# Latent maxima subtracted by GpSimd, and the relu's bias by products of one row, in an eight-core four-block kernel

## The chip, the cores and the metric

The kernel runs on one Trainium2 chip. Each of its 8 cores handles one sequence of 512 tokens by 128 features on its own; no data passes between cores. The time is the device time of the slowest core, in microseconds (us). A core has five engines with a queue of instructions each: TensorE (PE, matrix products; its weight loads are listed as PEld), VectorE (DVE), ScalarE (ACT), GpSimd (POOL) and SyncE (SP, here only DMA issues). An engine works through its queue in order, and waits between engines are semaphores. Products accumulate in PSUM, eight banks of 512 float32 numbers per partition; everything else is in SBUF, 128 partitions wide.

## The reference, cut to what matters

```python
x = x + layernorm(L0_attn(layernorm(x)))
x = x + layernorm(L0_ffn(layernorm(x)))      # ternary weights, relu
x = x + layernorm(L1_attn(layernorm(x)))
x = x + layernorm(L1_ffn(layernorm(x)))      # 8 experts, top 2

# L0_attn: 16 local heads of width 8 (window 128), and 4 latent heads over 64 pooled tokens:
lscores = einsum('bhsd,bhld->bhsl', rq, rk) * lscale
lscores = where(lat_allowed, lscores, NEG)
lattn   = softmax(lscores)                   # max, subtract, exp, sum, divide
lattn   = where(any allowed, lattn, 0)
lat_out = einsum('bhsl,bhld->bhsd', lattn, rv)
remote  = lat_out @ rout_w + rout_b
mixed   = gate * local + (1 - gate) * remote

# L0_ffn:
h   = relu(x @ quantize(W1).T + b1)          # [512, 128] -> [512, 512]
out = h @ quantize(W2).T + b2
```

## The kernel before

The 512 tokens lie as four tiles of 128. Each engine's program is written out by hand in one order; nothing is scheduled by a tool. Many operands are kept as a bfloat16 high part plus a bfloat16 low part, so a "split" writes the rounded value, and a second operation writes what the rounding left out.

**Layer 0 attention.** A loop over the 16 heads (`for h in range(H)`, on PE, DVE and ACT alike) works in groups of 4. For head h, TensorE makes the scores of the columns (`cols0`), ScalarE their exponential (line 600), and TensorE the values (`values0`) some heads later. Between them TensorE makes scores by rows for the next group (`rows0`), VectorE takes their row maxima (`max0`, lines 1454 and 1459, into `mxb`), TensorE turns the maxima (`turn_max0`, line 866), and ScalarE copies them, negated (`copy_max0`, line 568), for the column scores of that group. Row scores use PSUM banks 0 and 1; the turned values of a group (`turn_values0`, line 952) use bank 1 or 0 too, so the row scores of the last group wait until VectorE has copied the first turned group (`take_group`, line 1545, semaphore `o0_taken`).

The latent softmax is threaded into the same loop and lives in one tile `lp` of 128 x 1024 (tile name `region` in the profile): masked scores (`latent_in`, h = 4), maxima and subtraction (`latent_maxima`, h = 5, lines 1505 to 1508), exponential on ScalarE (line 619, h = 6), sums (`latent_sums`, h = 7, lines 1513 to 1515), the product with their reciprocals on GpSimd (line 433), turns of the weights on TensorE (`turn_latents`, line 962, heads 9 and 10), and products.

GpSimd also splits the large weights: `split_chunk(k)` (line 373) subtracts the high part from a float32 piece of 128 x 1024 that SyncE loads into one of two slots. Piece k + 1 is requested once split k - 1 is done (semaphore `split`). Three pieces are split inside layer 0, the next twelve only after the projections of layer 1.

**Layer 0 network.** After the attention's layer normalisation (`add_block`, `norm_rows`), TensorE turns the normalised rows (`turn_rows(1)`, line 807), ScalarE copies them as the high part, VectorE makes the low part (`low_xnT`, line 1424), and eight products of 512 columns fill PSUM banks 1 to 4. ScalarE adds `b1` and rectifies into float32 `h0f` (line 634), VectorE casts (line 1613) and subtracts (line 1615), and TensorE multiplies high and low part with the second weights into bank 5, which already holds `b2` by `bias_rows`. `keep_clock_up(n, ...)` are n products whose result nobody reads, put where TensorE would rest.

## Time and profile before

| | us |
|---|---|
| median of 3 runs (lowest, highest) | 290.06 (289.67, 290.14) |
| the profiled execution | 290.33 |
| its span, on core 7, the slowest (cores: 285.7 to 288.5) | 288.5 |
| PE busy, share of the span | 245.6, 85% |
| DVE busy | 217.7, 75% |
| ACT busy | 176.8, 61% |
| POOL busy | 159.3, 55% |

The span runs from the first to the last instruction of a core; the rest of the execution's time lies around it. In the timeline view a row is one instruction, or several alike merged into one (x4), with its start, its duration, engine, line and tiles; square brackets hold how long the engine had been idle before it, and whose result ended that. A row of several parts that overlap has the duration of the whole. PE is busy in 85% of the span, but the layer 0 stages, up to 97 us, are chains through all four engines, and there a wait shows in the brackets.

### The profile page before, as it was taken

What the parts mean: (1) busy time and instruction counts of PE and PEld (TensorE: products, weight loads), DVE (VectorE), ACT (ScalarE), POOL (GpSimd) and SP (SyncE); (2) the same over time, 40 slices, a digit from 0 to 9 for tenths busy, and PEclk for the clock granted to TensorE, in tenths of its full rate; (3) what the DMA queues carried; (4) which work ended last, traced back from release to release, by engine and by line L of the source; (5) the groups of instructions that cost most, each with busy time, mean ns of one, the idle gap of its engine ahead of it and who ended that gap; (6) DMA issues with size and microseconds to landing.
All of it is one profiled execution on the core that took longest, in us unless ns stands there. A gap on an engine that the chain in (4) does not pass through costs nothing. (4 is left out here: it accounts for less than half of the span.)

```text
span 288.5 us, 7244 instructions; the slowest of 8 cores (285.7 to 288.5 us)
## 1 busy us (share of the span) xinstructions
PE 245.6 (85%) x2834; PEld 180.7 (63%) x2834; DVE 217.7 (75%) x567; ACT 176.8 (61%) x334; POOL 159.3 (55%) x146
## 2 busy tenths in 40 slices
PE   7798767999987777789978878988999999999982
PEld 2345545675434444567747557766898787999981
DVE  5596697538568699999998998665957964768653
ACT  2568924463331574999968776756646578666660
POOL 3244458940000295789999395776505565567562
PEclk9999995999999999999999999999999999999998
DMA  6999844044000000000000005666100000000000
GB/s 156 219 172 167 242 130 144 3 73 75 1 0 2 0 0 3 0 3 3 2 0 2 2 0 151 178 180 160 69 3 2 2 0 3 3 0 13 11 0 18
DMA packets 7489, 15.84 MB, mean 55 GB/s; under 512 B 2048, under 2 KB 4256, under 8 KB 7200
## 3 DMA queue, kind: packets, MB, share of 16 engines
q1 hardware_dynamic: 6320, 10.95, 13.4%
q0 software_dynamic: 432, 3.93, 8.3%
q10 hardware_dynamic: 704, 0.50, 0.8%
q8 instruction: 22, 0.36, 0.5%
q14 instruction: 11, 0.09, 0.1%
HBM read 19.05 MB, written 0.26 MB: 67 GB/s over the span
## 5 line engine op out<-in xcount | busy, mean ns | idle before, releaser
L796 PE MATMUL ps<-region 64*128 64x256 bf16 (+7 forms) x524 | 52.4, 266 | 11.5 <-DVE mxw L1678 6.4
L503 POOL TENSOR_TENSOR region<-stage,region 128x512 bf16<-128x512 f32 x32 | 37.2, 1166 | 36.2 <-ACT region L772 36.0
L796 PE MATMUL ps<-xh,gu_b 128*128 128x256 bf16 x384 | 48.1, 273 | 0.8 <-DVE stage L1887 0.6
L796 PE MATMUL ps<-masks_b,ident_b 128*128 128x128 bf16 (+2 forms) x261 | 43.5, 286 | 5.7 <-DVE mv L1382 2.7
L796 PEld LDWEIGHTS ps<-region 64*128 64x128 bf16 (+3 forms) x524 | 28.9, 98 | 25.5 <-DVE mxw L1678 9.0
L1887 DVE TENSOR_TENSOR stage<-region,ps 128x256 f32<-128x256 f32 x64 | 26.4, 418 | 19.4 <-ACT region L778 18.6
L796 PEld LDWEIGHTS ps<-xh,gu_b 128*128 128x128 bf16 x384 | 36.0, 98 | 5.9 <-DVE stage L1887 2.4
L796 PEld LDWEIGHTS ps<-masks_b,ident_b 128*128 128x128 bf16 x261 | 19.9, 99 | 25.9 <-issue 12.3
L778 ACT ACTIVATE region<-ps 128x256 f32<-128x256 f32 x64 | 24.3, 386 | 16.6 <-PE ps L796 16.3
L1678 DVE TENSOR_REDUCE mxw<-ps 128x2 bf16<-128x512 f32 (+3 forms) x32 | 25.7, 824 | 4.4 <-PE ps L796 4.1
L796 PE MATMUL ps<-down_b,region 128*128 128x128 bf16 x384 | 26.5, 219 | 1.6 <-POOL region L503 1.6
L456 POOL TENSOR_TENSOR stage<-gu_b,csq 128x256 f32<-128x256 f32 x16 | 12.0, 751 | 27.8 <-ACT gu_b L650 27.7
L796 PEld LDWEIGHTS ps<-down_b,region 128*128 128x128 bf16 x384 | 23.8, 98 | 2.9 <-POOL region L503 2.2
L772 ACT CAST region<-stage 128x512 bf16<-128x512 f32 x32 | 19.7, 616 | 5.3 <-DVE stage L1887 5.1
L695 ACT ACTIVATE region<-ps 128x768 bf16<-128x768 f32 (+1 forms) x18 | 15.9, 884 | 10.3 <-PE ps L796 10.2
L796 PE MATMUL ps<-wqkv_b,xh 128*128 128x256 bf16 x144 | 19.4, 273 | 3.0 <-DVE gu_b L1632 1.7
L1459 DVE CUSTOM_DVE_ANT_0 ps<-ps,masks_b 128x256 f32<-128x256 f32 x48 | 19.0, 456 | 3.4 <-PE ps L796 3.4
L1685 DVE TENSOR_TENSOR region<-ps,region 128x768 bf16<-128x768 f32 (+1 forms) x18 | 18.7, 1039 | 3.5 <-ACT ps L696 3.4
L696 ACT ACTIVATE ps<-ps 128x768 f32<-128x768 f32 (+1 forms) x24 | 21.3, 886 | 0.0
L477 POOL TENSOR_TENSOR gu_b<-gu_b,rinv 128x512 f32<-128x512 f32 x16 | 16.7, 1041 | 8.0 <-issue 5.4
L796 PEld LDWEIGHTS ps<-wqkv_b,xh 128*128 128x128 bf16 x144 | 12.7, 98 | 6.6 <-DVE gu_b L1632 2.7
L394 POOL TENSOR_SCALAR region<-region,c_small 128x512 bf16<-128x512 bf16 x6 | 9.3, 1564 | 12.8 <-ACT region L543 12.8
(225 smaller groups left out, 517.1 us busy)
## 6 DMA issues: line engine op xcount, KB each, us to landing
gu_b<-in_gu POOLq DMA_DIRECT2D x1, 2048.0 KB, 23.2
first_w<-in_gu SPq DMA_DIRECT2D x4, 512.0 KB, 3.8
stage<-in_gu SPq DMA_DIRECT2D x4, 512.0 KB, 3.7
stage<-in_wqkv SPq DMA_DIRECT2D x2, 512.0 KB, 13.5
first_w<-in_down SPq DMA_DIRECT2D x2, 512.0 KB, 4.0
stage<-in_down SPq DMA_DIRECT2D x2, 512.0 KB, 4.5
down_b<-in_down POOLq DMA_DIRECT2D x1, 1024.0 KB, 9.8
wqkv_b<-in_wqkv POOLq DMA_DIRECT2D x1, 768.0 KB, 10.4
```

Source lines behind the costliest of these rows:

```text
L456: pool.tensor_tensor(dst[:, :, :, 0:mid], src[:, :, :, mid:HD1], sines(0, mid), ALU.mult)
L477: pool.tensor_tensor(zn[p % 2][a].rearrange("p (k d) -> p k d", d=HD1), rot1[a].rearrange("p (k d) -> p k d", d=HD1), rinv[:, a, :].unsque ...
L503: pool.tensor_tensor(h1[:, m % 4, 1, :], h1f[:, m % 4, :], h1[:, m % 4, 0, :], ALU.subtract)\
L695: act.activation(dst, src, ACT.Exp, scale=SCALE1).then_inc(e1, 1)
L696: act.activation(src, src, ACT.Exp, scale=SCALE1).then_inc(e1, 1)
L772: act.copy(h1[:, n % 4, 0, :], h1f[:, n % 4, :]).then_inc(h1_hi, 1)
L778: act.activation(gact[:, k % RING, :], ps[:, k % RING, 0:256], ACT.Gelu).then_inc(gelu_done, 1)
L796: return pe.matmul(o, l, r, start=start, stop=stop, skip_group_check=True)
L1459: last = dve.tensor_tensor_reduce(scores, scores, mask_rows, 1.0, NEG, ALU.add, ALU.max, mxb[:, g, qb, 2 * half + hh:2 * half + hh + 1])
L1678: last = dve.tensor_reduce(dst[:, :, 0:1], ps[:, 4:6, col:col + (qb + 1) * P], X, ALU.max)
L1685: dve.tensor_tensor(q[:, 1], ps[:, slot1(i):slot1(i) + 2, 0:w], q[:, 0], ALU.subtract).then_inc(lo1, 1)
L1887: dve.tensor_tensor(h1f[:, n % 4, 256 * part:256 * part + 256], gact[:, k % RING, :], ps[:, k % RING, 256:512], ALU.mult).then_inc(h1_read ...
```

## The change

There are two edits and some things that follow from them.

*Latent maxima.* VectorE still reduces and clamps the maxima, but the subtraction of 128 x 1024 goes to GpSimd, ahead of the splits of pieces 0 and 1; the split of piece 2 goes behind GpSimd's product with the sums. ScalarE's exponential of the latent scores goes from behind head 6 to behind the copy of the maxima at head 7.

*Relu.* `b1` is loaded as one row of 512 numbers and enters PSUM by four products of one row (`bias_columns`) ahead of the layer normalisation's end; the hidden tiles move from banks 1 to 4 to banks 7, 2, 3, 4. ScalarE rectifies straight into the bfloat16 high part, and VectorE makes the low part in one operation, max(PSUM, 0) minus the high part; the float32 tile, the cast and the semaphore `h_ready` go. Fifteen of the products that nobody reads go: twelve around the normalisation, three ahead of the second layer; three more go between its tiles.

```diff
             mask_keys(3)
+            pool.wait_ge(lmx_ready, 1)
+            pool.tensor_tensor(lpf, lpf, lat_bc(lmx), ALU.subtract).then_inc(ls_ready, 1)
             split_chunk(0)
             split_chunk(1)
-            split_chunk(2)
             pool.wait_ge(lsum_ready, 1)
             pool.tensor_tensor(lpf, lpf, lat_bc(lsum), ALU.mult).then_inc(lp_ready, 1)
+            split_chunk(2)
...
                     copy_max0(h // G0 + 1)
+                if h == 7:
+                    act.wait_ge(ls_ready, 1)
+                    act.activation(lp, lp, ACT.Exp, scale=SCALEL).then_inc(lexp, 1)
...
                 if h == 6:
                     take_values0(0)
-                    act.wait_ge(ls_ready, 1)
-                    act.activation(lp, lp, ACT.Exp, scale=SCALEL).then_inc(lexp, 1)
...
-                act.activation(h0f[:, f, :], bank(1 + f), ACT.Relu, bias=c["b1"][:, f:f + 1]).then_inc(h_ready, 1)
+                act.activation(h0[:, 0, f, :], bank(h_bank(f)), ACT.Relu).then_inc(h0_hi, 1)
...
+            def bias_columns(f):
+
+                mm(rows_of(h_bank(f)), b1_row[:, f * P:(f + 1) * P], onesf[0:1, :].unsqueeze(1).to_broadcast([1, T, P]),
+                   stop=False)
...
-                for n, k in ((norm, 8), (norm + 1, 4)):
+                for n, k in ((norm, 8 * (norm > 1)), (norm + 1, 4 * (norm > 1))):
...
             bias_rows(5, c["b2"])
+            pe.wait_ge(loaded["mlp"], all_of["mlp"])
+            for f in range(FC):
+                bias_columns(f)
             keep_clock_through(1)
...
-            keep_clock_up(4, 6, ident_b, masks_b[:, 0:512])
+            keep_clock_up(1, 6, ident_b, masks_b[:, 0:512])
...
-                    keep_clock_up(2, 6, ident_b, masks_b[:, 0:256])
+                    keep_clock_up(1, 6, ident_b, masks_b[:, 0:256])
...
                 step(dve.tensor_reduce(lmx[:, :, :], lp, X, ALU.max))
-                step(dve.tensor_scalar(lmx[:, :, :], lmx[:, :, :], -CLAMP, None, ALU.max))
-                rows = lp.rearrange("p t h l -> p (t h) l")
-                dve.tensor_tensor(rows, rows, lmx[:, :, :].rearrange("p t h -> p (t h)").unsqueeze(2)
-                                  .to_broadcast([P, T * LH, NLAT]), ALU.subtract).then_inc(ls_ready, 1)
+                dve.tensor_scalar(lmx[:, :, :], lmx[:, :, :], -CLAMP, None, ALU.max).then_inc(lmx_ready, 1)
...
-                dve.wait_ge(h_ready, f + 1)
-                dve.tensor_copy(h0[:, 0, f, :], h0f[:, f, :]).then_inc(h0_hi, 1)
                 dve.wait_ge(h0_hi, f + 1)
-                dve.tensor_tensor(h0[:, 1, f, :], h0f[:, f, :], h0[:, 0, f, :], ALU.subtract).then_inc(h0_lo, 1)
+                dve.scalar_tensor_tensor(out=h0[:, 1, f, :], in0=bank(h_bank(f)), scalar=0.0, in1=h0[:, 0, f, :],
+                                         op0=ALU.max, op1=ALU.subtract).then_inc(h0_lo, 1)
...
-        "w1": w["L0_ffn_W1"].T, "b1": w["L0_ffn_b1"].reshape(FC, P).T,
+        "w1": w["L0_ffn_W1"].T, "b1": w["L0_ffn_b1"].reshape(1, FF),
```

GpSimd's queue in the local attention before, from the last masked keys to the first ternary weight (`lsum`: sums of the latent softmax; `wqkv_b`: split weights):

```order
L394 TENSOR_SCALAR region<-region,c_small 128x512
L373 TENSOR_TENSOR wqkv_b<-stage,wqkv_b 128x1024 [waits high_wqkv_loaded,slot0_loaded]
L373 TENSOR_TENSOR wqkv_b<-first_w,wqkv_b 128x1024 [waits high_wqkv_loaded,slot1_loaded]
L373 TENSOR_TENSOR wqkv_b<-stage,wqkv_b 128x1024 [waits high_wqkv_loaded,slot0_loaded]
L433 TENSOR_TENSOR region<-region,lsum 128x1024 [waits lsum_ready]
L402 TENSOR_SCALAR region<-first_w,thr 128x512 [waits thr_set]
```

And now (`lmx`: the maxima):

```order
L398 TENSOR_SCALAR region<-region,c_small 128x512
L434 TENSOR_TENSOR region<-region,lmx 128x1024 [waits lmx_ready]
L377 TENSOR_TENSOR wqkv_b<-stage,wqkv_b 128x1024 [waits high_wqkv_loaded,slot0_loaded]
L377 TENSOR_TENSOR wqkv_b<-first_w,wqkv_b 128x1024 [waits high_wqkv_loaded,slot1_loaded]
L438 TENSOR_TENSOR region<-region,lsum 128x1024 [waits lsum_ready]
L377 TENSOR_TENSOR wqkv_b<-stage,wqkv_b 128x1024 [waits high_wqkv_loaded,slot0_loaded]
L406 TENSOR_SCALAR region<-first_w,thr 128x512 [waits thr_set]
```

The subtraction by `lmx` stands ahead of the first two splits, and the third split behind the product with `lsum`.

ScalarE's queue at heads 6 to 8 before (line 619 is the latent exponential, line 568 the copy of the maxima):

```order
L600 ACTIVATE gu_b<-ps 128x896 [waits sc0] x2
L579 COPY region<-ps 128x512 [waits pv0]
L619 ACTIVATE region<-region 128x1024 [waits ls_ready]
L568 ACTIVATE region<-ps 4x512 [waits nmT0_ps]
L600 ACTIVATE gu_b<-ps 128x896 [waits sc0]
L600 ACTIVATE region<-ps 128x896 [waits pv0,sc0]
```

And now, the same two on lines 596 and 574:

```order
L609 ACTIVATE gu_b<-ps 128x896 [waits sc0] x2
L585 COPY region<-ps 128x512 [waits pv0]
L574 ACTIVATE region<-ps 4x512 [waits nmT0_ps]
L596 ACTIVATE region<-region 128x1024 [waits ls_ready]
L609 ACTIVATE gu_b<-ps 128x896 [waits sc0]
L609 ACTIVATE region<-ps 128x896 [waits pv0,sc0]
```

The two have changed places; head 7's exponential, waiting for `sc0`, stands behind both as before.

TensorE's queue from the output products of the attention to the first layer of the network before (`c_b,onesf`: the row of `b2`; `masks_b,ident_b`: products that nobody reads):

```order
L796 MATMUL ps<-c_out_w,region 128x128 [waits mixT_ready]
L796 MATMUL ps<-c_out_w,region 128x128 x3
L796 MATMUL ps<-c_b,onesf 128x512
L796 MATMUL ps<-masks_b,ident_b 128x512 x8
L796 MATMUL ps<-masks_b,ident_b 128x512 [waits var_ready]
L796 MATMUL ps<-masks_b,ident_b 128x512 x3
L796 MATMUL ps<-masks_b,ident_b 128x512 [waits var_ready]
L796 MATMUL ps<-masks_b,ident_b 128x512 x2
L807 MATMUL ps<-c_ident_f,norm 128x128 [waits xn_ready] x4
L796 MATMUL ps<-masks_b,ident_b 128x512 x3
L796 MATMUL ps<-xh,region 128x512 [waits xnT_ready,quantized]
```

And now (`onesf,norm` with 512 columns: the rows of `b1`):

```order
L803 MATMUL ps<-c_out_w,region 128x128 [waits mixT_ready]
L803 MATMUL ps<-c_out_w,region 128x128 x3
L803 MATMUL ps<-c_b,onesf 128x512
L803 MATMUL ps<-onesf,norm 128x512 [waits loaded_mlp]
L803 MATMUL ps<-onesf,norm 128x512 x3
L803 MATMUL ps<-masks_b,ident_b 128x512 [waits var_ready]
L803 MATMUL ps<-masks_b,ident_b 128x512 x2
L814 MATMUL ps<-c_ident_f,norm 128x128 [waits xn_ready] x4
L803 MATMUL ps<-masks_b,ident_b 128x512 x3
L803 MATMUL ps<-xh,region 128x512 [waits xnT_ready,quantized]
```

Four products of one row stand where twelve unread ones stood, and the waits for the normalisation's statistics have come together ahead of the three that stay.

## Rows read from the trace of the kernel before

**Rows 1.** Core 0: span and granted clock; its turn of the latent weights (timeline, TensorE).
```profile
core 0: 288.5 us, clock 0.992
...
50.06 0.60 PE L962 MATMUL ps<-c_ident_f,region 128*128 128x128 f32 x4
```

**Rows 2.** Timeline, 37 to 52 us: start, duration, engine, line, operation; idle time, releaser.
```profile
37.25 1.22 DVE L1505 TENSOR_REDUCE lmx<-region 128x16 f32<-128x1024 f32 x1
...
38.05 2.14 POOL L373 TENSOR_TENSOR wqkv_b<-stage,wqkv_b 128x1024 bf16<-128x1024 f32 x1 [4.59 <-DMA stage<-in_wqkv]
...
38.50 1.71 DVE L1506 TENSOR_SCALAR lmx<-lmx 128x16 f32<-128x16 f32 x1
...
40.15 2.12 POOL L373 TENSOR_TENSOR wqkv_b<-first_w,wqkv_b 128x1024 bf16<-128x1024 f32 x1
...
40.16 0.55 PE L796 MATMUL ps<-region 128*128 128x256 bf16 x4
...
40.25 3.09 DVE L1508 TENSOR_TENSOR region<-region,lmx 128x1024 f32<-128x1024 f32 x1
...
43.27 0.42 DVE L1459 CUSTOM_DVE_ANT_0 ps<-ps,masks_b 128x256 f32<-128x256 f32 x1
...
43.38 1.06 ACT L619 ACTIVATE region<-region 128x1024 f32<-128x1024 f32 x1 [3.12 <-DVE region L1508]
...
44.90 1.20 DVE L1513 TENSOR_REDUCE lsum<-region 128x16 f32<-128x1024 f32 x1
...
44.95 0.59 PE L866 MATMUL ps<-ident_b,mxb 128*4 128x128 bf16 x4 [4.24 <-DVE mxb L1459]
...
45.58 0.59 ACT L568 ACTIVATE region<-ps 4x512 bf16<-4x512 bf16 x1 [1.14 <-PE ps L866]
...
46.14 0.18 DVE L1514 TENSOR_SCALAR lsum<-lsum 128x16 f32<-128x16 f32 x1
...
46.62 0.31 DVE L1545 COPY vmem<-ps 128x144 f32<-128x144 f32 x1
...
46.68 1.90 POOL L433 TENSOR_TENSOR region<-region,lsum 128x1024 f32<-128x1024 f32 x1 [0.74 <-DVE lsum L1515]
...
47.87 0.63 PE L796 MATMUL ps<-masks_b,ident_b 128*128 128x512 bf16 x1
...
51.10 0.60 PE L962 MATMUL ps<-c_ident_f,region 128*128 128x128 f32 x4
```

**Rows 3.** The same view of core 2, VectorE's subtraction of the maxima.
```profile
41.36 1.23 DVE L1508 TENSOR_TENSOR region<-region,lmx 128x1024 f32<-128x1024 f32 x1
```

**Rows 4.** Windows: width, busy time of PE, PEld, DVE, ACT, POOL; granted clock; DMA.
```profile
43.80:50.50 6.70, 5.55 (x44) 3.92 (x47) 4.54 (x18) 3.06 (x4) 5.94 (x4) 0.50 0.43 148
...
77.00:90.00 13.00, 11.11 (x73) 5.63 (x73) 9.92 (x34) 3.62 (x7) 0.00 (x0) 1.00 0.01 1
```

**Rows 5.** Timeline of TensorE and VectorE around the bias row, 76 to 83 us.
```profile
76.03 1.12 PE L796 MATMUL ps<-c_b,onesf 1*128 1x512 f32 x2
...
77.08 2.76 PE L796 MATMUL ps<-masks_b,ident_b 128*128 128x512 bf16 x12
...
81.12 1.12 DVE L1399 TENSOR_SCALAR norm<-x,mv,rstd 128x128 f32<-128x128 f32 x4
...
81.52 1.10 PE L807 MATMUL ps<-c_ident_f,norm 128*128 128x128 f32 x4
```

**Rows 6.** Timeline of VectorE and ScalarE in the relu stage, 83 to 91 us.
```profile
83.35 0.69 DVE L1424 TENSOR_TENSOR xh<-ps,xh 128x512 bf16<-128x512 f32 x1 [0.39 <-ACT xh L517]
...
84.67 2.43 ACT L634 ACTIVATE region<-ps,c_b 128x512 f32<-128x512 f32 x4 [1.42 <-PE ps L796]
...
85.39 0.43 DVE L1613 CAST region<-region 128x512 bf16<-128x512 f32 x1 [1.35 <-ACT region L634]
...
89.04 0.69 DVE L1615 TENSOR_TENSOR region<-region 128x512 bf16<-128x512 f32 x1
...
90.22 0.89 DVE L1379 BATCH_NORM_STATS2 bst<-ps 128x6 f32<-128x128 f32 x4 [0.49 <-PE ps L796]
```

More of the change, by code:

```diff
@@ L99, in build @@
         for name in ("ident_f", "bqk", "wv", "bv", "rq_w", "rq_b", "rkv_w", "rk_b", "rv_b",
-                     "small", "lmask", "rout_w", "rout_b", "out_w", "out_b", "glr", "b1", "b2",
+                     "small", "lmask", "rout_w", "rout_b", "out_w", "out_b", "glr", "b2",
                      "wo1", "gate_w", "tri"):
@@ L125, in build @@
         xn = norm[:, 0:512].rearrange("p (t d) -> p t d", t=T)
+        b1_row = norm[0:1, 512:1024]
         xnT = norm[:, 1024:1536]
@@ L239, in build @@
         all_of = {g: 16 * len(names) for g, names in loads.items()}
-        staged = {"masks": masks_f, "cs": cs, "qkn": qkn}
+        staged = {"masks": masks_f, "cs": cs, "qkn": qkn, "b1": b1_row}
         slots = (stage[:, 2, :], first_w[:, 0:1024])
@@ L246, in build @@
             q0_ps q0_hi q0_lo q0_minus q0_la km_dve km_act km_pool v0_cleared v0_ps v0_f rq_ps rq_ready pool_ready rkv_ps rkv_ready rvm_set
-            ls_ps ls_free lsum_ready ls_ready lexp lp_ready lpT_ps lpT_ready lat_ps lat_ready rem_ps rem_ready
+            ls_ps ls_free lmx_ready lsum_ready ls_ready lexp lp_ready lpT_ps lpT_ready lat_ps lat_ready rem_ps rem_ready
             sr0 mx0_done nmT0_ps nmT0_ready sc0 e0 pv0 oT_ready o0_ps o0_taken gz_ready gexp mix_ready
-            mixT_ps mixT_ready y_ps h_ps h_ready h0_hi h0_lo
+            mixT_ps mixT_ready y_ps h_ps h0_hi h0_lo
             pj b_copied b_sq b_t1 b_tk b_t2 b_red b_ln b_rinv b_z b_zn b_tr b_hi b_lo
@@ L258, in build @@
          q0_ps, q0_hi, q0_lo, q0_minus, q0_la, km_dve, km_act, km_pool, v0_cleared, v0_ps, v0_f, rq_ps, rq_ready, pool_ready, rkv_ps, rkv_ready, rvm_set,
-         ls_ps, ls_free, lsum_ready, ls_ready, lexp, lp_ready, lpT_ps, lpT_ready, lat_ps, lat_ready, rem_ps, rem_ready,
+         ls_ps, ls_free, lmx_ready, lsum_ready, ls_ready, lexp, lp_ready, lpT_ps, lpT_ready, lat_ps, lat_ready, rem_ps, rem_ready,
          sr0, mx0_done, nmT0_ps, nmT0_ready, sc0, e0, pv0, oT_ready, o0_ps, o0_taken, gz_ready, gexp,
-         mix_ready, mixT_ps, mixT_ready, y_ps, h_ps, h_ready, h0_hi, h0_lo,
+         mix_ready, mixT_ps, mixT_ready, y_ps, h_ps, h0_hi, h0_lo,
          pj, b_copied, b_sq, b_t1, b_tk, b_t2, b_red, b_ln, b_rinv, b_z, b_zn, b_tr, b_hi, b_lo,
@@ L312, in staged_chunk, with h_bank @@
             return "gu", ins["gu"][:, e, :], gu_b[:, 0, e, :], gu_b[:, 1, e, :]
+        def h_bank(f):
+            return (7, 2, 3, 4)[f]
         def qk_bank(i):
@@ L1043, in _ @@
                 for f in range(FC):
-                    last = mm(bank(1 + f), ternary_b[:, 0, f * P:(f + 1) * P], xh[:, part, :], start=part == 0,
+                    last = mm(bank(h_bank(f)), ternary_b[:, 0, f * P:(f + 1) * P], xh[:, part, :], start=False,
                               stop=part == 1)
```

1 line of the change is left out of this document (removed).

## The prediction

> **What bounds the kernel now.** I began with the spans of the cores: core 7, the one profiled, and core 0 both need 288.5 us, so the reported time hangs on either [rows 1]. The profiled execution took 290.33 us, 1.83 us of it outside core 7's span, and it stands 0.27 us above the median of 290.06 us. The chain that ended last is no help here, since both edited places lie before 91 us and it was followed back only into the last quarter of the span. So I read the timeline around each edited line, and asked at each what the tensor engine waited for, since everything behind it is queued in order.
>
> The first place is the latent softmax inside the local attention of layer 0. VectorE finds the row maxima at 37.25 us, clamps them at 38.50 and subtracts them at 40.25 [rows 2]. Only at 43.27 does it come to the last two pairs of row-maximum operations of head group 2, and these release TensorE's turn of the maxima at 44.95, after 4.24 us without work. That wait is the largest of TensorE before the layers of experts. The clamp of 16 numbers per partition took 1.71 us and the subtraction 3.09 us, while the same kind of clamp at 46.14 took 0.18 us. The reason is in GpSimd's rows: its first split runs from 38.05 and its second begins at 40.15, and the clamp ended at 40.21 with the first split, the subtraction at 43.34, 1.07 us behind the second split's end (40.15 + 2.12 = 42.27). Both VectorE operations stood still until a GpSimd operation was over. The maximum at 37.25 (1.22 us) and the two operations at 43.27 and 44.90 were not held, though splits ran beside them. On core 2, where the subtraction began when a split had just ended, it took 1.23 us [rows 3].
>
> The long wait has a second price. In the stretch from 43.80 to 50.50 us the granted clock was 0.50, so TensorE ran at 1.2 instead of 2.4 GHz, right behind its 4.24 us of rest [rows 4].
>
> The second place is the ternary network of layer 0, at 82 to 91 us. ScalarE hands over four rectified tiles, the first from 84.67 on, 0.58 us apart ((2.43 - 0.69)/3). VectorE then casts and subtracts per tile, 0.43 and 0.69 us, and needs 85.39 to 89.73 for the four; statistics follow at 90.22 [rows 6]. VectorE alone paces this stretch, at (89.04 + 0.69 - 85.39)/4 = 1.085 us per tile, where ScalarE would allow 0.58.
>
> **The latent stage.** The maxima end at 38.47 as before. GpSimd's queue now holds the subtraction ahead of the first split and waits for the clamp, so nothing holds the clamp: 0.18 us, done at about 38.7. VectorE goes straight on to the four maximum operations, 43.27 to 44.90 = 1.63 us before, so they end at about 40.35 instead of 44.90. The turn of the maxima then waits for TensorE's own score products, which ended at 40.71 (40.16 + 0.55). It starts there, 4.2 us earlier than now [rows 2].
>
> Not all of this arrives, because the next link is late. GpSimd subtracts from 38.75 to 40.65, at the 1.90 us of its product with the sums, an operation of the same size and types. ScalarE copies the turned maxima first (behind TensorE by 0.63 us in the slow clock; 0.4 us in the fast one is my estimate, from half the product's 0.59 us), about 41.1 to 41.7, and then exponentiates the latent scores, 1.06 us, to 42.8. VectorE takes the sums from 42.8 to 44.0. Behind the subtraction GpSimd has two splits of 2.13 us back to back, 40.65 to 42.8 to 44.9. The clamp of the sums is of the kind that was held at 38.50, so I let it wait for the second split's end, a new stall of 0.9 us. Reciprocal, head mask and the copy of the first turned group follow as now, 0.61 us from the clamp's end (46.14 + 0.18) to the copy's end (46.62 + 0.31), which gives about 45.6. TensorE's scores of group 3 need that copy, since they overwrite the bank it reads. They started at 47.87 and will start at about 45.6, **2.3 us earlier** [rows 2].
>
> The bounds of this term: without the new stall the copy ends at 44.8 and the gain is 3.1 us; if GpSimd's subtraction takes 3.09 us, as long as VectorE's did, both splits end 1.2 us later, the clamp with them, and the gain is 1.1. I take 2.3, since GpSimd's own row of 1.90 us is the nearest. What follows to the turn of the latent weights took 3.23 us (47.87 to 51.10) in the slow clock. Its waits shrink too: the normalised weights are ready at 45.5 + 1.90 = 47.4.
>
> The Trainium skill (GPSIMD Engine Reference, Specifications) says that GpSimd's SBUF interfaces are shared with VectorE, with contention for instructions in a two-port mode or with two SBUF inputs. By that rule the change only moves the conflict: one long subtraction leaves it, the clamp of the sums enters it. The trace agrees on the subtraction (3.09 against 1.23 us). If the rule did not touch the clamp, the sum would be larger by the 0.9 us above.
>
> The third split comes behind the product instead of ahead of it: GpSimd is busy to about 49.6 before it starts the ternary weights, and it ends its work some 1 us later than now. The ternary weights are needed only by the products behind the turns of 81.52 [rows 5], and the later splits come after the projections of layer 1, so this costs nothing. If the cover were gone, it would cost that 1 us. The third chunk's DMA is issued 2.6 us later, with the same slack. The exponential of head 7 now stands behind the latent one, ending at 43.8; it is needed by head 9's scores, behind the 45.6 above, so it costs nothing, and would cost 1.06 us uncovered.
>
> **The bias products.** TensorE gets four products of one row by 512 columns in float32. The one of the same shape at 76.03 took 1.05 us to the next start at 77.08 [rows 5]; four of them end at 81.3. The twelve filling products there (2.76 us) go, three stay, 0.65 us, hence 81.95. The four turns began at 81.52, but they are paced by VectorE's normalised rows, the last of which is out at 82.24 (81.12 + 1.12). Back to back four turns need 0.60 us (the row at 51.10), so they end at 82.55 against 82.62 (81.52 + 1.10). **Cost nothing**, with 0.1 us of slack; if each product took 0.1 us more than the row, it would cost 0.3. The cover is the layer normalisation on VectorE.
>
> **The relu stage.** ScalarE writes the bfloat16 high part directly. Its first tile ends at 84.67 + 0.69 = 85.36, as now. VectorE's one operation reads PSUM and a bfloat16 tile; the nearest is the low part of the input at 83.35, 0.69 us for the same size, and I let the step between two such operations be 0.65, a little less than one's length, as two in a row overlap. Four of them end at 85.39 + 3 x 0.65 + 0.69 = 88.0, instead of 89.73: 1.7 us. The last products and the statistics follow 0.49 us behind, as now. Bounds: 2.0 at ScalarE's step of 0.58; -0.1 if the combined operation costs as much as cast and subtraction together, 4 x (0.43 + 0.69) = 4.48 against 4.34. Fewer filling products are between, but the real ones arrive every 0.65 us instead of 1.085, so TensorE rests less. I take **1.7 us**, by the row of the same size, with ScalarE no slower for its missing bias. The load of the bias as one row instead of 128 short pieces lies before 30 us; I cost it at nothing.
>
> **Sum.** 2.3 + 1.7 = 4.0 us. The shift passes on, because each later stage starts from the one before, and the weight pieces that GpSimd still awaits are requested by its own progress. From 290.33 that is 286.3, and from the median of 290.06 it is **286.1 us**, my forecast.
>
> **Rivals.**
> *The clock stays up.* TensorE's new rest lasts from about 42.7 (scores of head 8) to 45.6, 2.9 us instead of 4.24. If the clock stays at 2.4 GHz, or falls and returns sooner, the 3.23 us to the turn of the latents shrink. Core 0 reached this turn at 50.06, core 7 at 51.10 [rows 1, 2]; I read the difference as slow clock that core 7 could still shed, about 1.0 us more, 5.0 in all: 285.1. For it: the shorter rest. Against it: 2.9 us is still the longest rest, and the trace shows the clock only behind 4.24.
> *The late link eats more.* Core 0 is just as long as core 7, yet reached the latent turn at 50.06, so it may have 1.0 us less to give back. If it decides, 4.0 - 1.0 = 3.0, 287.1. Its later stages then took 1 us more than core 7's, since both end together.
> *The relu stage does not gain*, by the bound of -0.1 above: 2.2 is left, 287.9. Against it: 0.69 us for the same operands.
> *Slower.* The products of one row may keep TensorE too idle for the full clock. If 1.2 GHz is granted from 77 us on, the bias products end at 77.08 + 8.4 = 85.5, the fillers 1.3 us later, and the turns start at 86.8, 5.3 us behind now; the turns lose 0.5 and the eight products of 512 columns 0.9 more. 6.7 - 4.0 = +2.7: 292.8. It decides as soon as the loss passes 4.0, which it does if the clock falls before about 79 us (2.2 us of products doubled, and the 0.5, 0.9 and fillers behind). For it: nothing like 4.2 us of such products stands in this trace. Against it: the single one at 76.03 left the clock at 1.00 from 77 to 90 us [rows 4].
>
> **Chances.** Forecast (285.5 to 286.7) 0.47, clock up 0.20, late link or core 0 0.22, relu stage flat 0.05, slower 0.04, and 0.02 that several small costs cancel everything. This kernel's measurement tells 0.2% (0.6 us) from no change. Faster 0.93, same 0.03, slower 0.04. The range reaches to both neighbours: 284.5 to 287.9.
>
> **What would show it.** The clamp of the maxima at 0.2 us with GpSimd at rest; GpSimd's subtraction at 1.9; TensorE's turn of group 2's maxima near 41; a new TensorE wait of some 2.9 us ended by VectorE's copy of the first turned group; the clamp of the sums drawn out to 0.9 us; the turns at 82 us unmoved in relation to the normalised rows; one VectorE operation of 0.7 us per tile, the statistics 1.7 us nearer to the first relu. The prediction is wrong if the granted clock falls between 77 and 90 us, if the scores of group 3 start later than 46.5, or if VectorE still needs 1 us per tile.

## The result and the profile after

The changed kernel takes 292.36 us (median of 6 runs, 290.93 to 293.2). The kernel before took 290.08 us (6 runs in the same session, 289.44 to 290.79). The ratio is 1.0075 with a 95% interval of 1.0054 to 1.0095: slower by 2.3 us, where 286.1 us was forecast. Slower by 0.5 to 1% is what the rival called "Slower" said, with a chance of 0.04 and a time of 292.8 us; how its number came so near is told below.

The profiled execution took 293.2 us, its slowest core is core 0. It is the slowest of the six runs, so its cores are longer than the mean of all runs. From the page of the changed kernel, the span and two rows in 40 slices of 7.3 us, and from the view of the cores the slowest:

```profile
span 291.4 us, 7221 instructions; the slowest of 8 cores (288.5 to 291.4 us)
PE   6798895998998877889988878988899999999982
PEclk9999797999759798999999999999999999999998
...
core 0: 291.4 us, clock 0.954
```

The eleventh and twelfth digits of the clock's row, 7 and 5, are 73 to 87 us, where TensorE is busy by the row above (9 and 9). The seventh digit, 7, is 44 to 51 us, in the latent stage. So the time is to be looked for in both edited places, in turn.

**The latent stage** of core 0, in the timeline (columns as in [rows 2]):

```profile
38.50 1.22 DVE L1520 TENSOR_REDUCE lmx<-region 128x16 f32<-128x1024 f32 x1
39.75 0.17 DVE L1521 TENSOR_SCALAR lmx<-lmx 128x16 f32<-128x16 f32 x1
40.01 1.91 POOL L434 TENSOR_TENSOR region<-region,lmx 128x1024 f32<-128x1024 f32 x1 [6.49 <-DVE lmx L1521]
41.58 0.39 PE L873 MATMUL ps<-ident_b,mxb 128*4 128x128 bf16 x4
42.62 1.06 ACT L596 ACTIVATE region<-region 128x1024 f32<-128x1024 f32 x1
43.71 1.22 DVE L1525 TENSOR_REDUCE lsum<-region 128x16 f32<-128x1024 f32 x1 [2.16 <-ACT region L596]
43.96 2.13 POOL L377 TENSOR_TENSOR wqkv_b<-first_w,wqkv_b 128x1024 bf16<-128x1024 f32 x1
44.96 1.16 DVE L1526 TENSOR_SCALAR lsum<-lsum 128x16 f32<-128x16 f32 x1
46.40 0.30 DVE L1557 COPY vmem<-ps 128x144 f32<-128x144 f32 x1
46.80 0.59 PE L803 MATMUL ps<-masks_b,ident_b 128*128 128x512 bf16 x1 [3.13 <-issue]
50.09 0.60 PE L969 MATMUL ps<-c_ident_f,region 128*128 128x128 f32 x4
```

Nearly every link is as predicted. The clamp of the maxima is no longer held (0.17 us), GpSimd subtracts in 1.91 us, and the clamp of the sums is held now (1.16 us), until the second split ends at 43.96 + 2.13 = 46.09. The Trainium skill (SBUF — State Buffer, Terms) says that VectorE and GpSimd take a shared port pair under an exclusive lock for a full instruction, so that the loser waits; the trace agrees for the two clamps, and the reduction at 43.71 was not held, though the second split began beside it (1.22 us). The scores behind the copy start at 46.80.

But the turn of the latent weights, the last row, is at 50.09, where core 0 of the kernel before had it at 50.06 [rows 1]. Counted from the row maximum's start (38.50, before 37.78) it comes 11.6 us later, before 12.3: core 0 gained 0.7 us, not 2.3. Core 7 gained 2.1 by the same count (13.85 before [rows 2], 11.76 after), and two things lie between. First, the 2.3 us were read on core 7. From the row maximum to the scores of group 3 it was 10.6 us there, but 8.6 to 10.9 on the eight cores of the kernel before, 9.7 in the mean, and now it is 8.3 on all. So at the scores the edit gave 1.4 us in the mean, and 2.3 on core 7. Second, from the scores to the latent turn it took 2.1 to 3.2 us before (mean 2.8), and takes 3.3 to 3.6 now on all cores but core 2 (1.99), since the granted clock is low there. The windows of cores 0, 1 and 2 show it (start:end, length, busy time and instructions of PE, PEld, DVE, ACT, POOL, then the granted clock, the DMA share and GB/s):

```profile
core 0: us, PE busy (x) PEld busy (x) DVE busy (x) ACT busy (x) POOL busy (x), PEclk, DMA share, GB/s
40.00:45.00 5.00, 3.48 (x42) 2.26 (x33) 2.81 (x12) 3.59 (x6) 4.99 (x3) 1.00 0.00 0
45.00:50.00 5.00, 3.20 (x37) 2.20 (x38) 3.14 (x9) 0.42 (x1) 4.61 (x3) 0.66 0.68 210
...
core 1: us, PE busy (x) PEld busy (x) DVE busy (x) ACT busy (x) POOL busy (x), PEclk, DMA share, GB/s
45.00:50.00 5.00, 4.09 (x40) 2.85 (x41) 2.46 (x10) 0.00 (x0) 4.60 (x4) 0.50 0.54 175
...
core 2: us, PE busy (x) PEld busy (x) DVE busy (x) ACT busy (x) POOL busy (x), PEclk, DMA share, GB/s
40.00:55.00 15.00, 11.99 (x135) 7.67 (x135) 8.67 (x34) 7.12 (x10) 14.35 (x9) 1.00 0.34 107
```

TensorE's rest is 2.8 to 3.2 us now, where it was 2.9 to 4.5 us over the cores before, but the clock falls behind it all the same, on seven of eight cores. The kernel before could have told: the prediction knew the slow clock only behind core 7's rest of 4.24 us, and core 2 had it behind 2.90 us. Core 2 of the kernel before:

```profile
44.19 0.39 PE L866 MATMUL ps<-ident_b,mxb 128*4 128x128 bf16 x4 [2.90 <-DVE mxb L1459]
...
45.00:50.00 5.00, 4.82 (x49) 3.32 (x48) 2.62 (x11) 2.04 (x3) 4.11 (x4) 0.66 0.34 105
```

A measure that takes in the whole stage is the time from the start of the latent row maximum to the statistics of the attention's output. Before it was 36.7 to 38.9 us, 37.5 in the mean over the cores; after it is 36.6 to 38.0 on seven cores, and 35.39 on core 2, the only one whose clock stays at 1.00. The mean over all eight is 37.2: of the 2.3 us promised, 0.3 arrive. That is less than the stage varies between profiles (in the kernels below that leave it alone the means are 36.5 to 38.6), but it stands in the mean of all as well: 37.1 us on 24 cores with the edit unmended, 37.4 on 36 without it.

**The relu stage** of core 0:

```profile
75.98 6.09 PE L803 MATMUL ps<-onesf,norm 1*128 1x512 f32 x8
80.10 1.11 DVE L1414 TENSOR_SCALAR norm<-x,mv,rstd 128x128 f32<-128x128 f32 x4
82.00 1.46 PE L803 MATMUL ps<-masks_b,ident_b 128*128 128x512 bf16 x3
83.25 1.06 PE L814 MATMUL ps<-c_ident_f,norm 128*128 128x128 f32 x4
84.35 0.59 ACT L523 CAST xh<-ps 128x512 bf16<-128x512 f32 x1 [4.49 <-PE ps L814]
85.38 2.78 PE L803 MATMUL ps<-xh,region 128*128 128x512 bf16 x8
87.55 2.07 ACT L641 ACTIVATE region<-ps 128x512 bf16<-128x512 f32 x4 [2.62 <-PE ps L803]
88.18 2.48 DVE L1625 SCALAR_TENSOR_TENSOR region<-ps,region 128x512 bf16<-128x512 f32 x4 [2.45 <-ACT region L641]
91.15 0.89 DVE L1394 BATCH_NORM_STATS2 bst<-ps 128x6 f32<-128x128 f32 x4 [0.49 <-PE ps L803]
...
76.00:77.00 1.00, 1.00 (x4) 0.51 (x3) 0.57 (x6) 0.30 (x1) 0.00 (x0) 0.96 0.00 0
77.00:87.00 10.00, 10.00 (x20) 3.72 (x20) 5.12 (x20) 0.88 (x2) 0.00 (x0) 0.50 0.00 0
87.00:88.00 1.00, 1.00 (x6) 0.44 (x4) 0.00 (x0) 0.45 (x1) 0.00 (x0) 0.92 0.00 0
```

The four bias products (eight records, two for each) were to end 4.2 us after they begin; they take 6.1. The normalised rows are out at 81.21, so VectorE no longer covers them: the turns wait for TensorE's own queue and start at 83.25. The eight products of 512 columns that follow take 2.78 us, where core 0 needed 1.89 before. From 77 to 87 us the granted clock is 0.50, that is 1.2 of 2.4 GHz, while PE is busy in 10.00 of 10.00 us. VectorE's one operation per tile is the success that was forecast: 2.48 us for four, where 3 x 0.65 + 0.69 = 2.64 was expected. From the statistics of the attention to those of the network it was 14.08 us on every core before; now it is 16.03 us on three cores and 14.34 on five, and not 14.08 - 1.7 = 12.4.

**Behind it** there is a third place that nobody had asked about. From ScalarE's cast of the normalised input of layer 1 to its copy of that layer's first turned maxima (`nmT`) it took 18.7 us on all cores before; now it takes 19.4 to 20.4 on seven cores, whose clock falls a second time at about 97 us.

Over the cores of the two profiled executions the mean span rose from 287.1 to 289.6 us, by 2.5: -0.3 in the latent stage, +0.9 in the relu stage, +0.9 in the third place, 0.8 more between that and the end, and 0.2 ahead of the latent stage. (In many of the later runs below one die of the chip ran at a lower clock as a whole; such dies are left out of every mean and count, and such runs out of every median and ratio.)

### The profile page after: what moved, and what is told of

Read it like the earlier page. It is cut to its first block and busy times, and to the rows that moved or that the text cites. A ratio compares the mean times of both kernels' runs of the same rounds, so it can differ in the third digit from the quotient of the medians.

```text
span 291.4 us, 7221 instructions; the slowest of 8 cores (288.5 to 291.4 us)
## 1 busy us (share of the span) xinstructions
PE 251.6 (86%) x2824; PEld 183.9 (63%) x2824; DVE 213.7 (73%) x562; ACT 175.9 (60%) x334; POOL 161.3 (55%) x147
## 5 line engine op out<-in xcount | busy, mean ns | idle before, releaser
L509 POOL TENSOR_TENSOR region<-stage,region 128x512 bf16<-128x512 f32 x32 | 37.2, 1167 | 36.2 <-ACT region L779 36.2
L803 PE MATMUL ps<-masks_b,ident_b 128*128 128x128 bf16 (+2 forms) x243 | 41.9, 290 | 7.8 <-issue 3.1
L1898 DVE TENSOR_TENSOR stage<-region,ps 128x256 f32<-128x256 f32 x64 | 26.4, 418 | 19.4 <-ACT region L785 18.6
L803 PEld LDWEIGHTS ps<-masks_b,ident_b 128*128 128x128 bf16 x243 | 18.6, 100 | 27.7 <-issue 17.6
L462 POOL TENSOR_TENSOR stage<-gu_b,csq 128x256 f32<-128x256 f32 x16 | 11.6, 727 | 31.6 <-ACT gu_b L657 31.6
L803 PE MATMUL ps<-wqkv_b,xh 128*128 128x256 bf16 x144 | 21.4, 294 | 2.5 <-DVE gu_b L1643 1.4
L1696 DVE TENSOR_TENSOR region<-ps,region 128x768 bf16<-128x768 f32 (+1 forms) x18 | 18.7, 1039 | 3.5 <-ACT ps L703 3.4
L803 PEld LDWEIGHTS ps<-wqkv_b,xh 128*128 128x128 bf16 x144 | 14.1, 106 | 6.8 <-DVE gu_b L1643 2.4
```

The lines of the kernel that those rows point to most:

```text
L462: pool.tensor_tensor(dst[:, :, :, 0:mid], src[:, :, :, mid:HD1], sines(0, mid), ALU.mult)
L509: pool.tensor_tensor(h1[:, m % 4, 1, :], h1f[:, m % 4, :], h1[:, m % 4, 0, :], ALU.subtract)\
L803: return pe.matmul(o, l, r, start=start, stop=stop, skip_group_check=True)
L1696: dve.tensor_tensor(q[:, 1], ps[:, slot1(i):slot1(i) + 2, 0:w], q[:, 0], ALU.subtract).then_inc(lo1, 1)
L1898: dve.tensor_tensor(h1f[:, n % 4, 256 * part:256 * part + 256], gact[:, k % RING, :], ps[:, k % RING, 256:512], ALU.mult).then_inc(h1_read ...
```

## The experiments

Ten kernels ran, two of them twice, in three sessions. Beside the ratio of the runs I take the mean span of the cores, over all runs of a kernel; its standard error is 0.1 to 0.2 us. The two differ, since the time is that of the slowest core: a kernel whose cores are spread wider is slower at the same mean. The kernel before had 287.28, 287.17 and 287.50 us in the three sessions, and each kernel is set against the value of its own; the changed kernel (288.93) had run earlier and is set against the first. "Latent" is the time from the row maximum to the attention's statistics, "relu" from there to the network's (before: 37.5 and 14.08), "falls again" the number of cores in the profile with a clock under 1.00 from 90 to 105 us.

| kernel | ratio of the runs (95%) | mean span against before | latent | relu | falls again |
|---|---|---|---|---|---|
| the change | 1.0075 (1.0054 to 1.0095) | +1.65 | 37.2 | 14.3 or 16.0 | 7 of 8 |
| latent_only | 1.0025 (1.0001 to 1.0049) | -0.13 | 35.4 to 38.1 | 14.08 | 5 of 8 |
| relu_only | 1.0029 (0.9996 to 1.0061) | +0.25 | 33.6 to 38.6 | 12.6 to 12.9 | 5 of 8 |
| bias_all_rows | 0.9949 (0.9930 to 0.9969) | -2.16 | 35.4 to 38.2 | 12.12 | none of 8 |
| fillers_one_row | 1.0050 (1.0020 to 1.0080) | +0.98 | 35.9 to 39.6 | 14.4 to 15.8 | 1 of 8 |
| relu_all_rows | one run | -0.19 | 36.6 to 39.1 | 12.12 | 5 of 6 |
| the same again | 0.9955 (0.9885 to 1.0025) | -0.84 | 36.8 to 40.1 | 12.12 | 4 of 6 |
| split_after_product | 0.9965 (0.9919 to 1.0012) | -3.20 | 35.0 to 36.2 | 12.1 | none of 8 |
| fillers_in_rest | 0.9916 (0.9878 to 0.9953) | -3.37 | 35.4 | 12.1 | none of 6 |
| both_mends | one run | -4.03 | 34.7 to 35.1 | 12.1 | 2 of 6 |
| the same again | 0.985 (0.9744 to 0.9956) | -4.07 | 34.7 to 35.1 | 12.12 | 1 of 8 |
| both_mends_fed | 0.9814 (0.9741 to 0.9887) | -4.03 | 34.7 to 35.1 | 12.12 | none of 8 |
| latent_mended | two runs, 288.7 and 288.8 us | -1.78 | 34.8 to 35.0 | 14.07 | 7 of 8 |

**One edit at a time.** latent_only keeps the old network, relu_only the old attention.

> Only the latent edit on the kernel before: GpSimd subtracts the maxima, the exponential moves behind the copy of the maxima, the third split goes behind the product. Theory A (the two edits are independent, and the loss comes from the one-row bias products): from the row maxima's start to the statistics of the attention's output it takes 35.4 to 38.0 us as in the changed kernel (36.7 to 38.9 before), the network stage stays at 14.1 us, and the time is 289.0 to 290.2. Theory B (the loss comes from the latent edit, which shifts everything behind it against the clock): slower than before, 291 or more, with the clock falling near 97 us on most cores.

> Only the relu edit on the kernel before: bias by four one-row products, the low part in one step, fewer unread products. Theory A: the granted clock falls to 0.50 between 76 and 83 us, the stage from the statistics of the attention's output to those of the network's takes 14.3 to 16.0 us instead of 14.1, and the time is 291 to 293, near the changed kernel. Theory B: the clock stays at 1.00 there, the stage takes 12.4 us, and the time is 288.4.

Neither edit alone is worth anything. latent_only gains on two cores, where the clock stayed up (35.4 us, clock 1.00 from 40 to 55 us), and loses on two, where it stayed down longest (38.1 us, 0.77); the other four have 36.7 to 37.0. The stages are those of Theory A, the rest is nearer to B: a median of 291.2 us (290.7 for the kernel before beside it), and a clock that falls near 97 us on five of eight cores. The mean span hardly moves, but the spread of the cores' spans grew from 1.0 to 1.6 us, and the slowest core is the time. relu_only fits neither theory. It still has 1.2 to 1.4 us of its gain in the stage (12.6 to 12.9 us), with a clock of 0.89 from 75 to 90 us, and gives it back behind the stage; its median was 291.1 us, no change by its interval. So the same one-row products cost 0.5 to 0.8 us in the stage here and 2.2 to 3.9 in the changed kernel. The clock was down for 3.4 us on every core here (on core 0 from 78.3 to 81.8 us), and for 6.8 us on five cores and some 10 on three there. In the stage it is the clock that makes the two together worse than each alone: in relu_only the granted clock from 75 to 90 us was 0.89, in the changed kernel 0.66 to 0.77.

**Rows of the bias products.** Both edits, but `b1` comes as 128 equal rows and is multiplied by 1/128, so that the same four float32 products use all rows:

```diff
-        b1_row = norm[0:1, 512:1024]
+        b1_row = norm[:, 512:1024]
...
-                mm(rows_of(h_bank(f)), b1_row[:, f * P:(f + 1) * P], onesf[0:1, :].unsqueeze(1).to_broadcast([1, T, P]),
+                mm(rows_of(h_bank(f)), b1_row[:, f * P:(f + 1) * P], partf[:, :].unsqueeze(1).to_broadcast([P, T, P]),
...
+            dve.memset(partf[:, :], 1.0 / P)
...
-        "w1": w["L0_ffn_W1"].T, "b1": w["L0_ffn_b1"].reshape(1, FF),
+        "w1": w["L0_ffn_W1"].T, "b1": rows(w["L0_ffn_b1"]),
```

> The changed kernel with the same four float32 products of 512 columns for the bias, but over all 128 rows (the bias on every partition, times a constant 1/128) instead of one row. Theory A (rows decide: products of one row leave the clock to fall): the clock stays at 1.00 from 75 to 90 us, the stage takes 12.4 us and the time is 287 to 289. Theory C (it is the missing unread products and the long float32 products, whatever their rows): the clock falls as in the changed kernel, the time stays at 292.

This separates the length of the products from their rows, since nothing else differs in TensorE's queue. Its core 0, timeline and window:

```profile
76.84 3.70 PE L804 MATMUL ps<-partf,norm 128*128 128x512 f32 x8
80.44 0.81 PE L804 MATMUL ps<-masks_b,ident_b 128*128 128x512 bf16 x3
81.28 1.10 PE L815 MATMUL ps<-c_ident_f,norm 128*128 128x128 f32 x4
...
74.00:88.00 14.00, 13.45 (x76) 6.80 (x75) 9.06 (x33) 5.11 (x9) 0.04 (x1) 1.00 0.01 1
```

The products take 3.70 instead of 6.09 us, the clock is 1.00 throughout, and the stage is 12.12 us on all cores, 1.96 below the kernel before. Theory A had said 12.4. The median of the runs is 289.4 us, 0.4 above its range, in a session in which the kernel before took 290.7. This kernel is faster than both.

**The same from the other side.** The kernel before, with its twelve unread products (`keep_clock_through(1)`) cut to one row, everything else alike:

```diff
-                    keep_clock_up(k, 6, ident_b, masks_b[:, 0:512])
+                    if norm == 1:
+                        keep_clock_up(k, 6, ident_b[0:1, :], masks_b[0:1, 0:512])
+                    else:
+                        keep_clock_up(k, 6, ident_b, masks_b[:, 0:512])
```

> The kernel before; only the twelve unread products around the first normalisation of the network stage use one row of weights and of moving data instead of 128 (same count, columns and type). Theory A: the granted clock falls to 0.50 in 77 to 83 us and the stage of 14.1 us takes 0.5 to 2.5 us more, time 290.5 to 292.5. Theory C: nothing changes, 290.1 and 1.00.

Core 4 of it:

```profile
75.61 2.75 PE L796 MATMUL ps<-masks_b,ident_b 1*128 1x512 bf16 x12
79.22 1.46 PE L796 MATMUL ps<-masks_b,ident_b 128*128 128x512 bf16 x3 [0.85 <-DVE mv L1385]
82.60 3.20 PE L796 MATMUL ps<-xh,region 128*128 128x512 bf16 x8
...
79.00:85.00 6.00, 5.78 (x16) 2.56 (x17) 2.84 (x10) 0.90 (x3) 0.00 (x0) 0.50 0.00 0
```

The one-row products last as long as full ones, 2.75 us for twelve (full ones had 2.76 [rows 5]), but the clock falls behind them, and the stage takes 14.4 to 15.8 us on every core; the median is 291.6 us. That is Theory A. So a product of one row keeps the engine busy in the profile and does not hold its clock. Only one row and 128 were tried; how many rows between them would do is not known. The Trainium skill (TensorE: Matmul & The Clock Gate, What's actually happening) says that the throttled clock is the default and that activity releases it; the two runs agree with it if activity is something else than the busy time that the profile shows.

**The relu edit alone, with all rows.**

> The relu edit alone, its bias products over all 128 rows; the latent softmax as before the change. Theory A: the stage from the statistics of the attention's output to those of the network's takes 12.1 us on every core (14.1 before), nothing else changes, and the mean span of a core falls by 1.9 us from the kernel before; the time is 288.2 to 289. If the latent edit is worth its 2 us, this kernel is slower by that than the one with both and all rows (289.4); if the latent edit only spreads the cores apart, it is as fast or faster than that one.

> The relu edit alone with its bias products over all rows, the same kernel as relu_all_rows, since one fast run of that is no comparison. If the relu edit's 1.95 us stays, 288.3 us and a ratio of 0.992 to 0.996. If the fall of the clock behind the stage comes again on most cores, as in the first profile, 289.2 to 290.2 and a ratio of 0.997 to 1.001; that is what I hold likelier.

The stage gives 1.95 us, as expected, but the mean span falls by 0.19 and 0.84 us and not by 1.9, and the one run of the first time took 291.3 us, not 288.2 to 289: a good part is lost behind the stage. The clock falls there again, on five of six cores and in the second run on four of six, as I held likelier, and the three runs of the second time have a median of 290.20 us. The ratio lies between the two expectations. With both edits (bias_all_rows) the mean span fell by 2.16 us and no core fell behind the stage, so what the latent edit is worth beside this one depends on whether that fall comes. Core 0 of the first run of this kernel, then windows of the same core, and the window of core 0 of the kernel before for comparison:

```profile
88.35 2.75 PE L801 MATMUL ps<-masks_b,ident_b 128*128 128x512 bf16 x11
93.01 0.82 PE L801 MATMUL ps<-masks_b,ident_b 128*128 128x512 bf16 x3 [1.90 <-DVE mv L1395]
...
90.00:97.00 7.00, 4.94 (x19) 2.09 (x19) 5.30 (x21) 2.35 (x4) 0.00 (x0) 0.83 0.00 0
97.00:101.00 4.00, 3.52 (x25) 2.44 (x24) 2.01 (x3) 2.72 (x7) 2.50 (x4) 0.87 0.00 0
```

```profile
90.00:97.00 7.00, 4.88 (x22) 1.89 (x20) 5.68 (x26) 2.46 (x4) 0.00 (x0) 1.00 0.00 0
97.00:101.00 4.00, 3.20 (x24) 2.29 (x25) 2.30 (x5) 2.95 (x7) 2.73 (x4) 1.00 0.00 0
```

TensorE rests for 1.90 us ahead of the turns of layer 0's last normalised rows, in this kernel and in the kernel before alike. Behind that rest the clock falls in the one (to 0.83 and 0.87 of these windows) and stays up in the other. The mean span of -0.19 (the second run: -0.84) against 1.95 us gained in the stage is the price of it, together with the variation of what follows.

**Mending the latent stage.** Three kernels stand on bias_all_rows. The first puts the second split behind GpSimd's product, so that the clamp of the sums meets no split; the second puts ten unread products into TensorE's rest, behind the scores of head 8; both_mends does both, with seven products:

```diff
             split_chunk(0)
-            split_chunk(1)
             pool.wait_ge(lsum_ready, 1)
             pool.tensor_tensor(lpf, lpf, lat_bc(lsum), ALU.mult).then_inc(lp_ready, 1)
+            split_chunk(1)
             split_chunk(2)
...
+                if h == 8:
+                    pe.wait_ge(thr_set, 1)
+                    keep_clock_up(7, 7, ident_b, masks_b[:, 0:512])
```

> Both edits, bias over all rows, and GpSimd's second split behind the product with the sums too, so that only one split follows the subtraction. Theory A: the clamp of the sums is held by the second split; here it takes 0.18 us instead of 0.85, the copy of the first turned group comes 0.7 us earlier, TensorE's rest shrinks from 3.1 to 2.4 us, and from the row maxima's start to the attention's statistics it takes 0.7 us less at the same clock, more where the clock no longer falls. Time 288 to 289. Rival: the clamp is slow for another reason, or the later splits hold other operations instead: no change from 289.4.

> Both edits, bias over all rows, and ten unread products of 128 rows and 512 columns (2.2 us) in TensorE's rest behind the column scores of head 8. They wait for nothing new. Theory A (the latent edit's gain is eaten by the clock that falls in this rest): the clock stays at 1.00 from 40 to 55 us on every core, the stretch from the row maxima's start to the attention's statistics is 35.4 us on all eight (35.4 to 38.1 without), the spread of the cores falls and the time is 287 to 288. Rival (the clock is a side effect, the stage is bound by VectorE and ScalarE): the stretch keeps its spread, 289.4.

> The second split moved as in the run before, and seven unread products in the rest. Theory A: 34.7 us from the row maxima's start to the attention's statistics on every core, clock 1.00 from 40 to 90 us, mean core span 3.5 to 4 us under the kernel before, time 286.5 to 287.5.

> The same kernel as both_mends, since one fast run of that is no comparison. The theory (the changed kernel loses only because its two new rests and its products of one row let the clock fall) expects 286.0 us (285.3 to 287.3), a ratio of 0.983 to 0.991, and a mean span of the cores 3.5 to 4.3 us under the kernel before. The rival, that what the mends give back in layer 0 is lost behind it (as in relu_all_rows, where the clock fell again at 97 us), expects 288 to 289.5 and 0.89 in the stretch behind the relu stage on half of the cores or more.

With the split alone the clamp of the sums takes 0.17 us on all cores and the rest shrinks to 2.15 us, but the clock still falls behind it on six of eight cores; the stage takes 35.8 us in the mean (37.3 in bias_all_rows), and the median is 289.0 us. With the unread products alone the clock stays at 1.00 and the stage is 35.4 us on all six cores that count, so the spread is gone, as the theory said; its median of 288.4 us is 0.4 above the range.

Core 4 of both_mends in its second run:

```profile
42.65 1.67 PE L804 MATMUL ps<-masks_b,ident_b 128*128 128x512 bf16 x7
44.11 0.17 DVE L1531 TENSOR_SCALAR lsum<-lsum 128x16 f32<-128x16 f32 x1
44.57 0.29 DVE L1562 COPY vmem<-ps 128x144 f32<-128x144 f32 x1
44.96 0.38 PE L804 MATMUL ps<-masks_b,ident_b 128*128 128x512 bf16 x1 [0.64 <-issue]
46.51 2.13 POOL L378 TENSOR_TENSOR wqkv_b<-first_w,wqkv_b 128x1024 bf16<-128x1024 f32 x1
46.95 0.60 PE L970 MATMUL ps<-c_ident_f,region 128*128 128x128 f32 x4
...
40.00:55.00 15.00, 14.18 (x165) 9.00 (x164) 7.97 (x34) 7.51 (x11) 13.11 (x8) 1.00 0.34 107
```

The clamp of the sums takes 0.17 us with no split beside it, the rest is 0.64 us, and from the clear scores at 44.96 to the latent turn it is 1.99 us where the changed kernel needed 50.09 - 46.80 = 3.29. On 14 of 14 cores in the two profiles the stage took 34.7 to 35.1 us at a clock of 1.00. In mean span each mend alone was worth 1.0 to 1.2 us over bias_all_rows, both 1.9, each kernel set against the kernel before of its own session. The one run of the first time took 285.6 us, under its range; the three of the second have a median of 286.94 us, in the range (the ratio is 0.985, with an interval of one per cent to either side), and only one core of eight fell behind the stage, so the rival is out here.

**The latent edit alone, mended.**

> Only the latent edit, with the second split behind GpSimd's product and seven unread products in TensorE's new rest; the relu stage is that of the kernel before. The theory (the latent edit's own gain of some 2.3 us was eaten by the clock) expects a clock of 1.00 from 40 to 55 us on all undisturbed cores, 34.7 to 35.1 us from the row maxima to attention's last statistics (before 37.5 in the mean), an unchanged 14.08 in the relu stage, and 288.0 us (287.3 to 289.0), a ratio of 0.990 to 0.996. The rival (the gain of any stage before 97 us is given back by a fall of the clock there) expects 289.5 to 290.5 and 0.89 from 90 to 105 us on most cores.

The stage takes 35.0 us in the mean and 34.85 to 35.04 on all eight cores, 2.5 us less than the mean of before, as the theory said. But on seven cores the clock falls again behind the relu stage, which itself had not changed (14.07 us), as the rival said. The mean span is 1.8 us lower and the two runs took 288.7 and 288.8 us, in the theory's range: a part of the gain is given back, not all.

**Feeding the last rest.** both_mends with ten instead of four unread products ahead of the statistics' end of layer 0's last norm:

> both_mends with six more unread products in the rest of 1.9 us that TensorE has ahead of the turns of layer 0's last normalised rows (ten in place of four). If the fall of the clock at 97 us comes from that rest, no core falls there (1.00 from 90 to 105 us on all undisturbed cores; in both_mends 0.89 on two of six), and the time is 0 to 0.7 us under both_mends_again. If the fall has another cause, it stays on some cores, and the time is the same within 0.3 us; it costs up to 0.3 more if the products stand in front of the turns.

TensorE's rest there shrank from 1.90 to 0.61 us. No core fell there, against one of eight in the run beside it; the medians (286.93 and 286.94 us) and the mean spans (283.47 and 283.43) are the same. With so few falls left the products had nothing to give back. This fits the theory and does not prove it.

## Why the prediction was wrong, step by step

- **The step that failed: "The bias products ... Cost nothing".** The term was 0, with a slack of 0.1 us. Measured in the stage it is 14.34 - 12.12 = 2.2 us on five cores and 16.03 - 12.12 = 3.9 on three. The duration of 4.2 us came from a product at full clock [rows 5]; four of them at full clock take 3.7 (bias_all_rows), so the length was not what failed. They took 6.1 on core 0 because the clock fell under them, and VectorE's normalised rows, which were to cover them, were out 2 us before the turns could start. The price of the slow clock was worked out, but as a rival with a chance of 0.04. The argument against it was that a single product of one row had left the clock at 1.00 [rows 4, 5]. What stood behind that single one were twelve full products, which the change takes away. Twelve removed products whose only function is to hold the clock were the evidence, and I read them as 2.76 us of saved time. The rival decided "before about 79 us"; the fall came at 77 on core 0, at about 79 on core 1. Its time of 292.8 us was near by luck: it took 6.7 us for the loss, where the stage shows 2.2 to 3.9, and against that counted the whole 4.0 us of gains, where the latent term gave 0.3; the 0.9 us at the third place and the 0.8 at the end were in no term.
- **The latent term, 2.3 us: mechanism right, size wrong, for two reasons.** Clamp, subtraction, held clamp of the sums and the rest of some 3 us came as written, and the scores of group 3 start 8.3 us behind the row maximum, as forecast (45.6 - 37.25). But the 2.3 us were core 7's, whose latent stage of 38.9 us was 1.4 above the mean; over the cores it was 1.4 us at that point. And the clock, which was to be no worse than before, stayed down longer behind the new rest: 0.77 from 40 to 55 us on four cores, where before it was 0.77 on two and 0.89 on six. 0.3 us in the mean came through. With the clock held it was 37.5 - 35.4 = 2.1 (fillers_in_rest, and core 2 of the changed kernel), and 2.5 with the second split moved as well (latent_mended). The rival "The clock stays up" came true on one core of eight.
- **"The late link eats more"** asked the right question, whether a core other than 7 has less to give back, and took 1.0 us for it. At the latent turn core 0 gained 0.7 us and core 7 2.1, so 1.4 less. It did not see the other effect of the clock: a rest behind which it falls on some cores and not on others spreads them apart, and the time is that of the slowest. The cores of latent_only had the mean of before, and the slowest core of a die stood 0.4 us later (288.76 against 288.36).
- **The relu step, 1.7 us: right.** VectorE's operation took 0.62 us per tile, and with the clock held the stage shrank by 1.96.
- **"The shift passes on"** failed for the part at 97 us: between 0.7 and 1.7 us were lost there on the cores whose clock fell. No step of mine looked at the clock behind the edited places.
- The splits moved behind, the later chunk's DMA, the exponential's place and the single-row load were costed at nothing, and no run shows them to cost anything: both_mends moves one more split and is 4.07 us faster than before, near the 2.5 + 1.96 of its two stages.

What stays open is why the same one-row products were followed by a slow clock of 6.8 to 10 us in the changed kernel and of 3.4 in relu_only, and why the clock falls at 97 us in some kernels and on some cores. The rest ahead of it is 1.90 us with and without a fall; latent_mended fell on seven cores and has the relu stage of before, bias_all_rows has the new one and fell on none. Both reach that rest about 2 us earlier than the kernel before (ScalarE's cast at 93.7 and 93.9 us in the mean, before 95.7). Also open is 0.8 us at the end of the profiled executions: in bias_all_rows, where the clock did not fall, that last part was as much longer in one profile, so it may be the variation of where GpSimd's splits meet VectorE.

## What to carry to other kernels

A product that nobody reads has a function, and a change that replaces it with real work has to keep that function: ask of the new work not how long it keeps TensorE busy but whether it holds the clock (here one row did not, 128 did), and read the granted clock in the stretch behind. An edit that shortens a chain moves rests of TensorE too, so its gain may need the rest to be filled in the same edit; here two edits that lost 2.3 us together won 4 us with 128 rows in place of one, one split moved and seven unread products. Of a kernel on eight cores read the stage on all of them before a term goes into the sum: 2.3 us were there to gain on core 7 and 1.4 in the mean, and core 2's trace already showed the slow clock behind a rest of 2.90 us. Read it on all of them afterwards too, since a clock that falls on some raises the slowest even where the mean is better.

## What the runs showed of the hardware

- Products of one row by 512 columns did not hold TensorE's clock, in bfloat16 (twelve, 2.75 us, clock 0.50 behind them on core 4 of fillers_one_row) and in float32 (6.1 us, 0.50 from 77 to 87 us at 10.00 of 10.00 us busy). The same float32 products over 128 rows held it at 1.00 and took 3.70 us.
- The weight loads of the one-row float32 products stood 0.43 us apart at the clock of 1.00 (76.41, 76.84) and 0.85 at 0.50 (77.60, 78.45); with 128 rows the step was (80.44 - 76.84)/8 = 0.45. The rows cost no time.
- A small clamp in SBUF on VectorE took 0.17 us beside an idle GpSimd and up to 1.2 (before, 1.71 on core 7) beside a split, until the split was over; the reduction of 1024 numbers beside the same splits stayed at 1.22 us.
- The same rest of TensorE, 1.90 us, was followed by a fall of the clock on some cores and by none on others. Rests of 2.15 us (split_after_product) were followed by a fall on six of eight cores, rests of 0.6 to 1.0 us (both_mends, fillers_in_rest) on none of 20.
